# Local attention: the maximum subtracted on VectorE, one exponential per unit, row sums on VectorE

## What was changed

The maximum is added (negated) by VectorE, from PSUM into the buffer of the probabilities; ScalarE then takes one exponential of the whole unit in that buffer, without bias and without sums; VectorE sums the rows. The scores of unit u wait for the subtraction of unit u-2, where they waited for its exponentials. The wait for a free probabilities' buffer moves from ScalarE to VectorE. The order tables of all five engines are new for most of their length; those of H and the last 78 slices of B are as before.

```diff
             def scores(u):
                 if u >= 2:
-                    pe.wait_ge(s["sum"], past("sum", 4 * (u - 1)))
+                    pe.wait_ge(s["lowered"], past("lowered", u - 1))
...
             def exponentials(u):
                 ln_exp()
-                act.wait_ge(s["max"], past("max", u + 1))
-                if u >= 3:
-                    act.wait_ge(s["probs_T"], past("probs_T", u - 2))
-                for i in range(NT):
-                    a = (4 + u % 2) * BANK + P * i
-                    nc.scalar.activation(unit2(probs2, u, 3)[:, i * P:(i + 1) * P], PS[:, a:a + P], ACT.Exp,
-                                         bias=neg_max2[:, 4 * u + i:4 * u + i + 1],
-                                         accum_out=sums2[:, 4 * u + i:4 * u + i + 1]).then_inc(s["sum"], 1)
+                act.wait_ge(s["lowered"], past("lowered", u + 1))
+                nc.scalar.activation(unit2(probs2, u, 3), unit2(probs2, u, 3), ACT.Exp).then_inc(s["expo"], 1)
...
                 nc.vector.reduce_max(neg_max2[:, 4 * u:4 * u + 4], bank(4 + u % 2).rearrange("p (i c) -> p i c", c=P),
                                      AX_X, negate=True).then_inc(s["max"], 1)
+                dve.wait_ge(s["max"], past("max", u + 1))
+                if u >= 3:
+                    dve.wait_ge(s["probs_T"], past("probs_T", u - 2))
+                nc.vector.tensor_tensor(unit2(probs2, u, 3).rearrange("p (n c) -> p n c", c=P),
+                                        bank(4 + u % 2).rearrange("p (n c) -> p n c", c=P),
+                                        neg_max2[:, 4 * u:4 * u + 4].unsqueeze(2).to_broadcast([P, 4, P]),
+                                        ALU.add).then_inc(s["lowered"], 1)
 
             def probabilities(u):
-                dve.wait_ge(s["sum"], past("sum", 4 * u + 4))
+                dve.wait_ge(s["expo"], past("expo", u + 1))
+                nc.vector.reduce_sum(sums2[:, 4 * u:4 * u + 4], unit2(probs2, u, 3).rearrange("p (n c) -> p n c", c=P),
+                                     AX_X).then_inc(s["sum"], 1)
+                dve.wait_ge(s["sum"], past("sum", u + 1))
                 nc.vector.reciprocal(inv_sums2[:, 4 * u:4 * u + 4], sums2[:, 4 * u:4 * u + 4]).then_inc(s["inv_sum"], 1)
...
         ORDER = {
             "vector":
-                "H1 A5 H1 A11 H1 A7 H2 A3 H1 A17 B1 A2 B1 A1 B1 A1 B1 A1 B1 A2 B2 A2 B2 A1 B1 A2 B1 A1 B2 A1 B4 A1 "
+                "H1 A5 H1 A11 H1 A7 H2 A3 H1 A17 B1 A2 B1 A1 B1 A1 B2 A3 B1 A1 B1 A1 B2 A1 B1 A2 B1 A1 B3 A1 B3 A2 "
...
```

More of the change, by code:

```diff
@@ L377, in network @@
         B_NAMES = ("o_sq o_ms o_log o_inverse o_final s1_mm s1 yT shift_low shift_high qk_mm v sq v_copied ss clip log_ss inverse "
-                   "normed_qk cos sin rotated rotated_q turn_q turn_k turned_q turned_k v_back scores max sum inv_sum probs "
+                   "normed_qk cos sin rotated rotated_q turn_q turn_k turned_q turned_k v_back scores max lowered expo sum inv_sum probs "
                    "probs_T probsT_copied context ctxT wo y_new step_mm low high "
@@ L403, in network @@
                          rotated=NT, rotated_q=NT, turn_q=NT, turn_k=NT, turned_q=NT, turned_k=NT, v_back=32,
-                         scores=UNITS2, max=UNITS2, sum=4 * UNITS2, inv_sum=UNITS2, probs=UNITS2, probs_T=UNITS2,
+                         scores=UNITS2, max=UNITS2, lowered=UNITS2, expo=UNITS2, sum=UNITS2, inv_sum=UNITS2, probs=UNITS2, probs_T=UNITS2,
                          probsT_copied=UNITS2, context=UNITS2, ctxT=G2, wo=1, y_new=1, step_mm=1, low=1, high=1, stats=NT,
```

## The computation

```python
def local_attention(q, k, v):            # 8 heads, DIM_HEAD 64, WINDOW 64
    ...                                  # each window looks at itself and the one before
    sim = jnp.einsum('bhwid,bhwjd->bhwij', bq, bk)
    sim = jnp.where(mask, -jnp.finfo(sim.dtype).max, sim)
    attn = jax.nn.softmax(sim, axis=-1)  # over 128 keys
    out = jnp.einsum('bhwij,bhwjd->bhwid', attn, bv)
    return out.reshape(b, h, n, d)

x = x + s * g         # s: causal attention of 16 heads, g: silu of a mixture of experts
xn = _layernorm(x, axis=-1)
s = _L1_attn_ref(xn, ...)            # chunked delta rule
g = _silu(_L1_ffn_ref(xn, ...))      # DEPTH 2 of: local_attention, then a gated MLP
x = x + s * g
```

## Where the time went without the edit

| | before |
|---|---|
| median of 3 runs | 2315.08 us |
| profiled execution: time, span | 2335.69 us, 2333.9 us |
| TensorE busy | 1782.9 us (76%) |
| VectorE busy | 1370.8 us (59%), 2969 instructions |
| ScalarE busy | 1284.1 us (55%), 3404 instructions |
| GpSimd busy | 538.3 us (23%) |
| chain that ended last | PE 46%, DVE 19%, issue 16%, ACT 13%, POOL 5%, DMA 1% |

### Its profile

How to read it: one execution, slowest core, us unless ns; L and a number is a source line. 1 busy time by engine, 2 the same in 40 slices (tenths; PEclk the granted TensorE clock), 3 DMA queues, 4 the chain that set the end, 5 groups by cost and what they waited for, 6 DMA issues and landing times.

```text
span 2333.9 us, 53974 instructions
## 1 busy us (share of the span) xinstructions
PE 1782.9 (76%) x22372; PEld 1097.7 (47%) x22372; DVE 1370.8 (59%) x2969; ACT 1284.1 (55%) x3404; POOL 538.3 (23%) x597
## 2 busy tenths in 40 slices
PE   4688466986789776986778767977788767977877
PEld 3344234455445544455445535554445535455445
DVE  7633457474746557474757666574847566564654
ACT  1565338762676437662776448652776338752533
POOL 1222032220503032220503041302403041210330
PEclk6689678996879777996999878987889778986999
DMA  8424430012100200012100310032000310010000
GB/s 245 131 69 113 98 98 18 2 25 56 28 3 17 56 20 18 2 38 45 25 3 17 59 17 19 1 67 25 17 3 17 61 15 18 2 22 16 17 0 21
DMA packets 130208, 88.90 MB, mean 38 GB/s; under 512 B 75426, under 2 KB 120908, under 8 KB 126892
## 3 DMA queue, kind: packets, MB, share of 16 engines
q1 hardware_dynamic: 124332, 64.47, 11.6%
q10 hardware_dynamic: 2560, 14.68, 2.7%
q0 software_dynamic: 3072, 6.30, 2.1%
HBM read 41.77 MB, written 28.97 MB: 30 GB/s over the span
## 4 chain that ended last, share of the span: by engine, by line
PE 46%; DVE 19%; issue 16%; ACT 13%; POOL 5%; DMA 1%; SPq 0%; DVEq 0%; POOLq 0%; ACTq 0%
PE PS L599 5%; PE PS L1318 5%; ACT work_a L809 4%; PE PS L1427 4%; DVE work_a L947 3%; PE PS L1345 2%; PE PS L571 2%; ACT work_a L829 2%; DVE work_a L998 2%; POOL area_b L1698 2%; PE PS L1438 2%; PE PS L507 2%; PE PS L609 2%; PE PS L755 2%; PE PS L1396 2%
## 5 line engine op out<-in xcount | busy, mean ns | idle before, releaser
L809 ACT ACTIVATE work_a<-PS,work_a 128x512 bf16<-128x512 f32 (+3 forms) x512 | 266.1, 544 | 66.0 <-DVE work_a L947 65.9
L1698 POOL TENSOR_TENSOR area_b<-area_b,tables 128x256 f32<-128x256 f32 x256 | 209.5, 837 | 394.5 <-DVE area_b L1606 394.5
L947 DVE TENSOR_REDUCE work_a<-PS 128x2 f32<-128x1024 f32 (+3 forms) x256 | 202.2, 820 | 90.7 <-PE PS L484 90.5
L829 ACT ACTIVATE work_a<-PS 128x1024 f32<-128x1024 f32 (+1 forms) x192 | 169.5, 883 | 102.1 <-PE PS L484 101.2
L1512 ACT ACTIVATE area_b<-PS,neg_max 128x128 f32<-128x128 f32 x512 | 183.7, 391 | 21.8 <-DVE neg_max L1619 21.8
L1318 PE MATMUL PS<-wqkv,area_b 128*128 128x512 f32 x384 | 188.4, 621 | 9.2 <-DVE area_b L1606 8.1
L599 PE MATMUL PS<-work_a 128*64 128x512 f32 (+3 forms) x1024 | 180.9, 453 | 0.0
L1712 POOL TENSOR_TENSOR rstd_b<-var_eps_b,minus_half 128x4 f32<-128x4 f32 x16 | 16.4, 1027 | 634.0 <-DVE var_eps_b L119 634.0
L1345 PE MATMUL PS<-area_b 64*64 64x128 f32 (+1 forms) x2048 | 149.8, 286 | 16.3 <-ACT area_b L1512 9.4
L537 PE MATMUL PS<-work_a 64*128 64x512 bf16 (+3 forms) x512 | 81.9, 364 | 99.9 <-ACT work_a L809 84.9
L1345 PEld LDWEIGHTS PS<-area_b 64*64 64x64 f32 x2048 | 118.8, 144 | 53.2 <-issue 31.7
(11 more groups left out here) (309 smaller groups left out, 4100.6 us busy)
## 6 DMA issues: line engine op xcount, KB each, us to landing
work_a<-stack_d SPq DMA_DIRECT2D x32, 512.0 KB, 8.2
stack_d<-area_b SPq DMA_DIRECT2D x48, 192.0 KB, 3.1
v_back<-area_b ACTq DMA_DIRECT2D x16, 512.0 KB, 5.7
v_back<-area_b ACTq DMA_DIRECT2D x16, 384.0 KB, 3.7
stack_d<-area_b SPq DMA_DIRECT2D x32, 128.0 KB, 2.7
area_b<-in_L_attn_x_dram SPq DMA_DIRECT2D x4, 512.0 KB, 6.6
stack_d<-work_a SPq DMA_DIRECT2D x4, 512.0 KB, 7.2
work_a<-xnT_d SPq DMA_DIRECT2D x8, 256.0 KB, 3.1
```

Source lines behind the costliest of these rows:

```text
L809: nc.scalar.activation(dump0[:, n % 2 * T:n % 2 * T + (i + 1) * P], PS[:, a:a + (i + 1) * P], ACT.Exp, bias=neg_max0[:, k:k + 1], accum_ou ...
L829: nc.scalar.activation(probsT[:, a:a + 2 * n].rearrange("p (e c) -> p e c", e=2), PS[:, 0:1024].rearrange("p (e c) -> p e c", e=2)[:, :, 0 ...
L947: nc.vector.reduce_max(neg_max0[:, 2 * g * NT + i:(2 * g + 2) * NT:NT], at[:, :, Q_AT[i]:Q_AT[i] + (i + 1) * P], AX_X, negate=True).then_i ...
L1698: nc.gpsimd.tensor_tensor(to[:, n, :, r, :], src[:, n, :, 1 - r, :], table(2 * n + 1, t)[:, 32 * r:32 * r + 32].unsqueeze(1).to_broadcast( ...
```

## Measured

New time over old: 1.0193, so slower.

The changed kernel took 2363.69 us (median of 4 runs, 2362.37 to 2368.42); beside it the kernel before took 2315.52 us. The ratio is 1.0193 (95% interval 1.0169 to 1.0217): 1.9% slower, 48 us.

What follows compares the result with a forecast made beforehand. VectorE was to become the fullest engine beside stream A; 35% of its 22 us less 40% of ScalarE's 12.5 us gives 2.7 us for each of seven sequences, 19 us, plus zero to 3 us in the last: 2335 us, 2290 to 2378.

Steps and rivals of the forecast that it cites:

- VectorE gets about 1.37 us a unit, and becomes the fullest engine where the units run: Beside stream A: subtraction 0.69 us and row sum 0.68 us a unit, 175 us in all, leave VectorE full or nearly so.
- 35% of VectorE's added 22 us a sequence lies on the path: In the seven overlapped sequences, 35% of the 22 us that two added passes give VectorE per sequence lengthens the kernel.
- 40% of ScalarE's 12.5 us a sequence comes back: In seven overlapped sequences, ScalarE is relieved of 0.78 us a unit, 12.5 us a sequence; 40% of it shortens the kernel.
- The rival, 44 us faster: ScalarE held the units back; half its 12.5 us kept over seven sequences, 2271 us; faster by over 0.3% had chance 0.24.
- The last sequence costs zero to 3 us: Last sequence: TensorE is busy 19.98 of 20 us, VectorE rises from 11.40 to about 20 us; cost zero to 3 us.
- The new tables can spread the units: New order tables can place the local attention's units over slices where VectorE idles; no size of its own given.

## Review

### Why the prediction missed: the direction held, the size was less than half

The changed kernel took 2363.69 us against 2315.52 us, 48 us more, where 20 us more had been forecast. The main cause of the loss is the two passes over 128x512 added to VectorE for each of the 128 units (a unit is 128x512 scores of the local attention). They fill VectorE while the units run: beside stream A, the attention of the next sequence woven into the same engines, it is busy 29.23 of 30.1 us and 32.49 of 35.2 us in the two layers of one sequence, where it had been at 20.77 of 25.6 and 24.28 of 32.9 us. Dropping either pass, with all else changed, gave 2315.73 us (row sums dropped) and 2320.61 us (subtraction dropped) beside 2321.99 us for the kernel before. Two such passes that nothing waits for, added to the kernel before, cost 82 us.

The step that failed is the time taken back for ScalarE: 35 us were subtracted for its lighter work, and that work made lighter by itself gave 15 us. The steps one by one:

- *VectorE gets about 1.37 us a unit, and becomes the fullest engine where the units run.* It held, and was the mechanism. The busy time grew by 1.27 us a unit (162.6 us over 128): a pass of 0.69 us overlaps the next by 0.1 us where nothing depends on it. The prediction, and the note on busy times ahead of it, took busy times to count overlap twice. They don't: 1.27 us, less than two durations of 0.69 us, shows that overlap is counted once, and the stretches could have been read as they stood.
- *35% of VectorE's added 22 us a sequence lies on the path.* In size this came out near what was seen, by luck; its form was wrong. The share was picked and not read from a row. It stood for 54 us over seven sequences. By adding up, 48 us measured plus the 15 us of ScalarE's lighter work less 7 us for the new order tables leaves 56 us for the passes, where the forecast had 54 us and up to 3 us more for the last sequence; that is an estimate, for their load was never measured alone under the new tables. Under the old tables it was 82 us, 57% of the busy time that VectorE gained there (1515.0 less 1370.8 us, 144 us). And no single share describes it: in the fourth sequence's first layer VectorE had 25.6 less 20.77, 4.8 us idle, and one pass over 7 to 8 units, 0.60 us each, takes 4.2 to 4.8 us. With one pass the stretch took 25.8 and 26.0 us, as long as before; with two it took 30.1 us. Over the kernel the ratio to the one before was 0.9966 and 1.000 with one pass and 1.0193 with two. The prediction compared its sum with stretches of 36 and 34 us of the third sequence; from the first to the last row maximum those two layers took 26.5 and 32.4 us, so VectorE had 5.8 us idle in the first and not 9.9.
- *40% of ScalarE's 12.5 us a sequence comes back.* This is the term that failed: 35 us over seven sequences. With one exponential of 128x512 in place of four of 128x128, VectorE's work unchanged, the kernel gained 15 us, for 99.6 us less of ScalarE's busy time (1284.1 to 1184.5 us), 15%. Though ScalarE was the fullest engine of the first layer's stretch (23.49 of 25.6 us), the stretch averaged 26.2 us without that work and 26.5 us with it. That each engine also waits in a fixed order for the others is a likely reason; it was not tested. Beside the two passes even the 15 us did not show: under the old tables two passes cost 82 us with ScalarE's work as before, and the changed code, with that work lightened and the passes in the unit's chain, 88 us. The rival, 44 us faster because ScalarE held the units back, is answered by the same run.
- *The last sequence costs zero to 3 us.* It cost 7 us: from the store of the seventh sequence to that of the eighth 197.0 us against 189.8 us. TensorE's 19.98 of 20 us had been read as a full engine. VectorE's time was not compared with the pace of the first units, whose maxima had been 1.8 us apart: VectorE alone needs 2.86 us a unit, and each layer's 8 units took 20.7 us instead of 18.2, which is 5 of the 7 us.
- *The new tables can spread the units.* They do: with the old tables the changed code took 2412.08 us, ratio 1.038, and with the new ones 1.0193. They nearly halve the loss. That they have a cost of their own was put at nothing: on the old code they cost about 7 us (ratio 1.0029).

Of the 28 us between the forecast and the result, 20 are ScalarE's term (35 less 15) and 7 the tables' own cost, if the parts may be added. Under the old tables they may not: 82 us for the load less the 15 us given back make 67 us, and both together cost 88 us. The other 21 us come with the passes' place in the unit's chain and with their interaction; no run separated these two.

Per sequence beside stream A the forecast was 2.7 us; the medians give 48 us less 7 us of the last sequence, 5.9 us for each of the seven others. In the profiles the fourth sequence took 262.2 us from store to store after and 256.0 us before, but from the second sequence to the sixth the kernel before ranged from 256.0 to 264.3 us, in an execution 20 us above its median. The run with the row sums dropped is the better neighbour, as its profiled execution took 2315.29 us: its 16 stretches of units, two layers of eight sequences, add up to 462 us, and those of the changed kernel to 505 us. So 43 of the 47 us between these two executions lie in the stretches where the units run.

The Trainium skill, in "Perfetto Trace Analysis", section "Optimization Strategy", says that a kernel can have several regimes with a different most-contended engine in each. The trace agrees: over the whole kernel VectorE was at 59% before and 65% after, and the loss sits in stretches where it is at 92% to 97%. The section "Optimizing Scalar/DVE Operations" of the same page of the Trainium skill says that where VectorE is saturated, moving work from it to ScalarE may help. This change moved work the other way, into an engine that it thereby filled; read backwards, from the changed kernel to the one before, the 48 us point the same way.

### What to carry to other kernels

Before work is moved to another engine, take that engine's idle time in the stretch where the work will run, from the first unit to the last, and not over the kernel, and compare it with the added time. In the first layer here, 4.8 us of idle time took in one pass and the stretch stayed; with two passes, 8.5 us more work, it grew by 4.5 us. So a share of the added time is the wrong form for the price, and adding two cheap steps can cost far more than twice one. Idle time is no promise either: in the second layer VectorE had 8.6 us idle for 8.2 us of added work, and the stretch grew by 2.3 us; it grew by 2.6 us when the order tables alone were new. Relieving an engine that looks fullest pays little if nothing shows the others waiting for it; here 100 us less work gave 15 us.

### What the runs showed of the hardware

Four exponentials of 128 with the row sum as a side output took ScalarE 1.38 us; one of 128x512 had a median of 0.631 us from SBUF (changed kernel) and 0.693 us from PSUM (the kernel before with its four exponentials merged). The saving on busy time was 0.72 and 0.78 us a unit.

VectorE's pass of 128x512 took 0.69 us, whether it subtracted from PSUM or multiplied in SBUF, 0.72 us to a dependent successor and 0.60 us to an independent one. The Trainium skill, "VectorE: DVE Perf Modes", section "The TRN2 errata — SBUF-src ops pay a fixed extra latency per instruction", gives a duration of (N+151)/0.96 ns for an fp32 addition of two tensors with N elements a partition, 691 ns for N = 512; the trace's 0.69 us agrees.

In the profiled execution of the kernel before, sequences with the same VectorE and ScalarE work differed by 3%, and TensorE's granted clock differed with them. Its levels are 1.2 and 2.4 GHz, and the rows give the mean as a share of the higher one. Store to store of three sequences; the columns are stretch, length, busy time of TensorE, its weight loads, VectorE, ScalarE and GpSimd, clock, DMA share and GB/s:

```profile
562.10:826.40 264.30, 208.07 (x2731) 129.64 (x2719) 159.13 (x330) 153.26 (x415) 62.08 (x69) 0.84 0.11 25
...
1084.40:1340.40 256.00, 199.60 (x2752) 124.04 (x2740) 159.16 (x332) 153.04 (x415) 62.00 (x69) 0.89 0.13 26
...
1598.60:1862.60 264.00, 209.20 (x2780) 130.82 (x2767) 159.37 (x332) 153.27 (x415) 62.04 (x69) 0.84 0.14 25
```

Where the mean was 0.89 a sequence took 256.0 us, where it was 0.84 it took 264. In the changed kernel the same sequences had 0.86 to 0.87 and took 261.1 to 262.8 us. Within the kernel before, the first layer's stretch of units took 25.4 us at a clock of 0.99 to 1.00 and 27.9 us at 0.86, with VectorE busy 20.7 to 21.0 us in each. A part of the difference between the kernels may thus be the clock's answer to where the units lie; no run separated it. It is not the whole: at the same clock of 0.94 that stretch took 26.5 us in the kernel before and 30.3 us with two passes added to VectorE.
